# All context quantisation on one engine: 15 full and two half pieces move from ScalarE to VectorE

**Trace summary.** How to read it: one execution, slowest core, us unless ns; L and a number is a source line. 1 busy time by engine, 2 the same in 40 slices (tenths; PEclk the granted TensorE clock), 3 DMA queues, 4 the chain that set the end, 5 groups by cost and what they waited for, 6 DMA issues and landing times.

```text
span 584.8 us, 7745 instructions
## 1 busy us (share of the span) xinstructions
PE 552.7 (95%) x2939; PEld 441.3 (75%) x2939; DVE 337.6 (58%) x429; ACT 272.3 (47%) x338; POOL 40.1 (7%) x32
## 2 busy tenths in 40 slices
PE   0698889999999999999999999999999999999997
PEld 0343335888888888888888888888888888987885
DVE  4575578755766454764547645476095486587420
ACT  4696467443366443564435644345153263542310
POOL 5000000004300000000000000000000000019000
PEclk9998999999999999999999999999999999999999
DMA  8999999995754556445564454664158411968210
GB/s 353 424 420 422 421 413 363 312 361 177 255 176 145 188 172 198 161 143 189 170 197 162 143 190 169 201 229 151 66 192 310 145 40 46 323 245 260 100 37 36
DMA packets 55856, 127.30 MB, mean 218 GB/s; under 512 B 3608, under 2 KB 37400, under 8 KB 51224
## 3 DMA queue, kind: packets, MB, share of 16 engines
q1 hardware_dynamic: 55248, 122.78, 59.8%
q0 software_dynamic: 576, 4.19, 2.0%
q10 hardware_dynamic: 8, 0.00, 0.0%
HBM read 124.86 MB, written 2.10 MB: 217 GB/s over the span
## 4 chain that ended last, share of the span: by engine, by line
PE 84%; DMA 11%; SPq 2%; DVE 2%; ACT 1%; issue 0%; ACTq 0%; DVEq 0%
PE ps L1068 44%; PE ps L1088 20%; PE ps L1098 10%; DMA ctx_raw<-ctx_pieces 8%; DMA raw<-qkv_pieces 3%; PE ps L1161 1%; PE ps L1184 1%; PE ps L1171 1%; PE ps L1276 1%; SPq L265 1%; DVE rows L666 1%; PE ps L1024 1%; PE ps L985 1%; PE ps L993 1%; PE ps L1290 1%
## 5 line engine op out<-in xcount | busy, mean ns | idle before, releaser
L763 DVE TENSOR_TENSOR w_lo<-raw,w_hi 128x2048 fp32r<-128x2048 f32 x80 | 190.0, 2383 | 120.9 <-ACT w_hi L457 118.6
L457 ACT ACTIVATE w_hi<-raw 128x2048 fp32r<-128x2048 f32 (+1 forms) x80 | 148.2, 1856 | 183.6 <-PE ps L1068 114.0
L1068 PE MATMUL ps<-w_hi,xT 128*128 128x512 f32 x512 | 159.8, 392 | 1.2 <-ACT w_hi L443 0.6
L1088 PE MATMUL ps<-xT,w_hi 128*128 128x512 f32 x512 | 124.0, 394 | 0.0
L1068 PEld LDWEIGHTS ps<-w_hi,xT 128*128 128x128 f32 x512 | 95.6, 188 | 23.9 <-ACT w_hi L445 1.4
L1088 PEld LDWEIGHTS ps<-xT,w_hi 128*128 128x128 f32 x512 | 93.9, 188 | 19.8 <-issue 0.5
L1068 PE MATMUL ps<-w_lo,xT 128*128 128x512 f32 x256 | 97.7, 389 | 0.0
L1098 PEld LDWEIGHTS ps<-xT,w_lo 128*128 128x128 f32 x512 | 65.7, 191 | 2.5
L1098 PE MATMUL ps<-xT,w_lo 128*128 128x256 f32 x512 | 66.4, 283 | 0.0
L1068 PEld LDWEIGHTS ps<-w_lo,xT 128*128 128x128 f32 x256 | 48.1, 188 | 9.7
L1068 PE MATMUL ps<-w_hi,attT_hi 128*128 128x512 f32 x128 | 50.5, 395 | 0.0
(11 more groups left out here) (119 smaller groups left out, 388.8 us busy)
## 6 DMA issues: line engine op xcount, KB each, us to landing
raw<-qkv_pieces SPq DMA_DIRECT2D x96, 512.0 KB, 4.9
ctx_raw<-ctx_pieces SPq DMA_DIRECT2D x30, 1024.0 KB, 17.7
raw<-ow_pieces SPq DMA_DIRECT2D x32, 512.0 KB, 4.6
raw<-base_pieces SPq DMA_DIRECT2D x32, 512.0 KB, 4.8
x<-x_in SPq DMA_DIRECT2D x2, 1024.0 KB, 9.8
ctx_raw<-ctx_pieces SPq DMA_DIRECT2D x4, 512.0 KB, 17.4
out<-x SPq DMA_DIRECT2D x8, 256.0 KB, 4.1
raw<-aw_pieces SPq DMA_DIRECT2D x8, 136.0 KB, 2.2
```

Source lines behind the costliest of these rows:

```text
L457: act.activation(dst, src, ACT.Copy).then_inc(w_hi_ready, 1)
L763: dve.tensor_tensor(dst, src, hi, ALU.subtract).then_inc(w_ready, 1)
L1068: ins = pe.matmul(ps[:, first_bank + b, :], a[:, kt, tok], w[:, j, cols], start=kt == 0 and n == 0, stop=closes and kt == KT - 1 and n == ...
L1088: pe.matmul(ps[:, (SET_B if pair else SET_A) + t, :], w_hi[:, i, cols], xT[:, kt, :, :].rearrange("p a n -> p (a n)"), start=kt == 0, stop ...
```

**Timings so far.**

- median of 3 runs: 586.0 us (585.97 to 586.11)
- profiled execution, its own time: 586.55 us
- its span in the trace: 584.8 us
- PE busy over the span: 552.7 us (95%)
- DVE busy: 337.6 us (58%)
- ACT busy: 272.3 us (47%)
- chain that ended last, by engine: PE 84%, DMA 11%, SP's queue 2%, DVE 2%, ACT 1%

**Task.**

```python
x = x + xattn(layernorm(x), ctx_4096)      # x (2,128,2048), ctx_4096 (2,2048,2048), fp32
x = x + attn(layernorm(x))                 # 32 heads, qkv 2048x6144, output 2048x2048
x = x + ffn(layernorm(x))                  # base 2048x2048 plus top-2 of 8 rank-16 experts

def xattn(x1, x2):                         # both sides fake-quantised to 0..255
    q1 = (clip(round(x1 / s1 + z1), 0, 255) - z1) * s1
    q2 = (clip(round(x2 / s2 + z2), 0, 255) - z2) * s2
    return matmul(q1, q2)
```

**Patch.** DVE quantises every piece of the context, in the order of their numbers, with the instruction that it used for the odd ones. ACT's calls, and the function that they called, go. The even and the odd counters stay, so that PE and SP wait on the same counters as before. DVE's list of work becomes longer, with each even piece set ahead of the odd one beside it. Since ACT no longer counts the even pieces itself, it waits for their counter before it writes the first weights over the old context slots.

```diff
-            act.wait_ge(quant_ready, 1)
-
             ln_root(1, 0)
-            ctx_quantise(0)
             xq_scale_shift(0)
-            ctx_quantise(2)
             xq_copies(0)
             xq_sums(0)
-            ctx_quantise(4)
...
-            ctx_quantise(26)
-            ctx_quantise(28)
-            act.wait_ge(ctx_used, HALF_FROM - PIECES + 1)
-            for half in range(2):
-                act.wait_ge(ctx_half_in[0][half], 16)
-                act.activation(ctx_bytes[:, 2, half_of(half), 0], ctx_raw[:, CTX_SLOTS - 2, half_of(half)], ACT.Identity,
-                               scale=inv_s2[:, 0:1], bias=quant[:, 3:4]).then_inc(ctx_even, 1)
...
             act.wait_ge(ctx_odd, CTX_PIECES // 2 - 2)
+            act.wait_ge(ctx_even, CTX_PIECES // 2 - 2)
             split_v0(0)
...
                 dve.tensor_scalar(ctx_bytes[:, j, :, 0], ctx_raw[:, ctx_slot(c, j), :], inv_s2[:, 0:1],
-                                  quant[:, 3:4], ALU.mult, ALU.add).then_inc(ctx_odd, 1)
+                                  quant[:, 3:4], ALU.mult, ALU.add).then_inc(ctx_odd if j % 2 else ctx_even, 1)
...
             ln1_start(0)
+            ctx_quantise(0)
             ctx_quantise(1)
             ln1_affine(0)
+            ctx_quantise(2)
             ctx_quantise(3)
...
+            ctx_quantise(24)
             ctx_quantise(25)
             xT_rest(0, 0)
             x1_update(1, 1)
+            ctx_quantise(26)
             ctx_quantise(27)
+            ctx_quantise(28)
             ctx_quantise(29)
             x1_update(1, 2)
-            dve.wait_ge(ctx_used, CTX_PIECES - PIECES)
-            for half in range(2):
-                dve.wait_ge(ctx_half_in[1][half], 16)
-                dve.tensor_scalar(ctx_bytes[:, 3, half_of(half), 0], ctx_raw[:, CTX_SLOTS - 1, half_of(half)],
-                                  inv_s2[:, 0:1], quant[:, 3:4], ALU.mult, ALU.add).then_inc(ctx_odd, 1)
+            for last, quantised in enumerate((ctx_even, ctx_odd)):
+                dve.wait_ge(ctx_used, HALF_FROM + last - PIECES + 1)
+                for half in range(2):
+                    dve.wait_ge(ctx_half_in[last][half], 16)
+                    dve.tensor_scalar(ctx_bytes[:, 2 + last, half_of(half), 0],
+                                      ctx_raw[:, CTX_SLOTS - 2 + last, half_of(half)],
+                                      inv_s2[:, 0:1], quant[:, 3:4], ALU.mult, ALU.add).then_inc(quantised, 1)
```

More of the change, by code:

```diff
@@ L405, in _ @@
                .then_inc(quant_spread, 1)
-            act.wait_ge(quant_ready, 1)
             ln_root(1, 0)
-            ctx_quantise(0)
             xq_scale_shift(0)
-            ctx_quantise(2)
             xq_copies(0)
             xq_sums(0)
-            ctx_quantise(4)
             ln_root(2, 1)
-            ctx_quantise(6)
             add_row_term(0)
             xq_scale_shift(1)
-            ctx_quantise(8)
-            ctx_quantise(10)
             xq_sums(1)
-            ctx_quantise(12)
-            ctx_quantise(14)
             xq_copies(1)
             add_row_term(1)
-            ctx_quantise(16)
-            ctx_quantise(18)
             ln_root(3, 0)
-            ctx_quantise(20)
-            ctx_quantise(22)
-            ctx_quantise(24)
             xT_round(0, 0)
-            ctx_quantise(26)
-            ctx_quantise(28)
-            act.wait_ge(ctx_used, HALF_FROM - PIECES + 1)
-            for half in range(2):
-                act.wait_ge(ctx_half_in[0][half], 16)
-                act.activation(ctx_bytes[:, 2, half_of(half), 0], ctx_raw[:, CTX_SLOTS - 2, half_of(half)], ACT.Identity,
-                               scale=inv_s2[:, 0:1], bias=quant[:, 3:4]).then_inc(ctx_even, 1)
             def split_v0(j):
@@ L717, in _ @@
             ln1_start(1)
+            ctx_quantise(4)
             ctx_quantise(5)
@@ L720, in _ @@
             ln1_affine(1)
+            ctx_quantise(6)
             ctx_quantise(7)
             x1_update(0, 0)
+            ctx_quantise(8)
             ctx_quantise(9)
             ln1_quantise(1)
+            ctx_quantise(10)
             ctx_quantise(11)
@@ L727, in _ @@
             row_terms(1)
+            ctx_quantise(12)
             ctx_quantise(13)
             x1_update(0, 2)
+            ctx_quantise(14)
             ctx_quantise(15)
+            ctx_quantise(16)
             ctx_quantise(17)
@@ L734, in _ @@
             ln_start(3, 0)
+            ctx_quantise(18)
             ctx_quantise(19)
@@ L737, in _ @@
             normalise(0)
+            ctx_quantise(20)
             ctx_quantise(21)
             x1_update(1, 0)
+            ctx_quantise(22)
             ctx_quantise(23)
+            ctx_quantise(24)
             ctx_quantise(25)
```

**Estimate beforehand.** The prediction took the transfers to set the pace up to 98 us, with PE busy from there to the end. It added 0.4 us to 586.0 us for 586.4 us, between 585.5 and 588.0 us.

**Outcome.** New time over old: 1.0031, so close to no change.

The changed kernel took 588.28 us (median of 15 executions, 586.05 to 589.61), the kernel before 586.19 us in the same comparison (15 executions, 585.97 to 587.38). The ratio is 1.0031, with a 95% interval of 1.0023 to 1.0039: slower by about 0.3%.

A forecast was written before the change was run, and what follows sets the result against it.

The forecast's parts named there:

- the transfers set the pace: Up to 98 us: the stream of transfers goes on unbroken and the first weight block lands at 96.9 us as before.
- DVE's greater load: In the context's quantisation: 15 x 1.35 = 20.2 us more for DVE, besides two halves, none of it on the path.
- the place of the danger: Piece 26, behind other DVE work, ready near 81.5 instead of 78.8 us; PE's gap grows from 1.1 to nearly 4 us.
- the slow clock: Behind PE's gap at piece 26: half-speed matmuls may follow, costing some 1.7 us more.
- strongest way to be slower: Near 99 us: slow clock and DVE's late normalisation add up, PE idles over 1.5 us, about 588 us; slower overall 0.28.
- most of PE's delay is absorbed: PE's 1 to 2.5 us delay mostly vanishes waiting for weights until 97 us; 0 to 1 us passes through DVE's second normalisation.

**Why the prediction was wrong.**

**The measured cause.** The change made the kernel 0.3% slower (588.28 us against 586.19 us) through one of the 32 pieces of the context. Piece 26 stood behind two other jobs in DVE's list, and PE idled 3.5 us for it near 80 us instead of 1.1 us. Most executions (11 of 15) were long and show a lower mean clock; in the two long ones that were traced PE's clock fell to half for several matmuls right behind this gap, and DVE, which could begin its last work on the context only behind them, gave PE its next input too late. With that one piece given back to ScalarE the kernel took 586.42 us. In one comparison that piece alone, moved in the kernel before, took 587.81 us, as much as the whole change; with the gap filled by 15 useless matmuls the changed kernel took 586.92 us there, although the piece came no earlier. With DVE's list reordered behind the context, the gap left as it was, it took 586.48 us, beside 588.35 us for the change as it is.

**Right: the transfers set the pace and DVE's greater load doesn't stop them.** The prediction said the stream of transfers would go on unbroken and the first weight block land at 96.9 us. The last half was there at 96.85 us, and the other even pieces on DVE brought and cost nothing measurable (ratio 0.9998, interval 0.9989 to 1.0008, with only piece 26 undone).

**Right: the place of the danger.** It named piece 26, ready near 81.5 us, and a gap of nearly 4 us. The trace has 81.3 us and 3.52 us.

**Half right: the slow clock.** It said that half-speed matmuls may follow the gap and cost some 1.7 us. In a traced long execution of the changed kernel (588.22 us) three groups of four matmuls took 1.38, 1.71 and 1.36 us instead of 0.86, a loss of 1.9 us; this is called a shallow slow stretch here. In two other traces, of kernels with the same late piece, the stretch was deeper and cost 2.8 and 2.9 us. But the prediction treated the fall as a chance and priced the sum with little of it. In fact 11 of 15 executions took 587.46 us or more, all with a mean clock below 1.00: the long form was the likeliest case. The prediction's strongest way to be slower, the slow clock and DVE's late normalisation together at about 588 us, is the one that came, with PE idle for 1.0 us where it said over 1.5.

**Wrong, the step that failed: that most of PE's delay is absorbed while PE waits for the first weight block, so that only 0 to 1 us passes through DVE's second normalisation, and so 0.4 us in the sum.** DVE normalises the second of the two batches behind the context, and PE transposes what it gives. These transposes began 1.4 us late behind a shallow slow stretch (100.42 us instead of 99.00), and 2.4 us late behind a deep one (101.45 us, in the kernel before with piece 26 alone moved). PE itself could catch up: in the shallow case its first 24 weight matmuls ended only 0.2 us later (99.39 against 99.16 us), and in a deep one, where it did not have to wait for DVE, it began the transposes 1.2 us late. DVE doesn't catch up. Between the last context matmul and the transposes it has a fixed row of work, 93.26 to 100.37 us in the shallow case: the last chunk's update, statistics, the low parts of a weight piece (2.3 us) and the normalisation. The wait for the weight block doesn't shorten this row. Before the change the normalisation ended at 97.88 us and PE took it up at 99.07 us, 1.2 us to spare; in the changed kernel at full speed it ended at 98.68 us, and 0.3 us was left (timeline of the kernel before, then of the changed kernel):

```profile
96.53 1.35 DVE L619 TENSOR_SCALAR group<-x,mean_var,rstd 128x2048 f32<-128x2048 f32 x1
99.07 1.91 PE L1024 MATMUL ps<-ident,group 128*128 128x128 f32 x16
```

```profile
97.33 1.35 DVE L587 TENSOR_SCALAR group<-x,mean_var,rstd 128x2048 f32<-128x2048 f32 x1
99.00 1.91 PE L1009 MATMUL ps<-ident,group 128*128 128x128 f32 x16
```

The half pieces that also moved to DVE are enough for this shift of 0.8 us: with piece 26 back on ScalarE the row still began at 91.60 us, against 91.57 us in the changed kernel and 90.77 us before. The shallow slow stretch made the row 1.7 us later still; less the 0.3 us this gives the 1.4 us that came out. With the normalisation put ahead of the low parts, and a slow stretch still there in the trace, the median fell from 588.35 to 586.48 us on the same chip.

**What the level of the clock shows.** In the slow stretch a matmul of 512 columns takes 0.43 us, elsewhere 0.215 us: 1.2 and 2.4 GHz. The same program with the same gap of 3.52 us ran on at full speed in one execution and at half speed in another. The Trainium skill, "TensorE: Matmul & The Clock Gate", section "Part 1: The HAM clock gate", says that the lower level is the default and activity releases the higher one, and that the place of the switch differs from run to run because the monitor that sets the clock runs freely and isn't reset when the kernel starts. It says the latter of the rise of the clock; the two executions here differ in a fall, which fits, but no run here shows the reason.

Two things stay open. Whether the fall of the clock could have been forecast as the usual case from the profile before isn't shown; that profile had one fall, behind a gap of 2.1 us. Of the five traces with a gap of 3.5 to 3.7 us ahead of piece 26, four have slow matmuls behind it. And short executions still scatter between 586.0 and 587.4 us, in the kernel before too, with nothing in the traces that explains it.

**What to carry to other kernels.**

When work moves to an engine that runs its list in order, look for the one instruction that lands behind others and leaves TensorE idle for microseconds, and price the slow matmuls behind that gap as a likely case: here 11 of 15 executions were long. Then follow the delay past TensorE: what other engine must do after the last slow matmul, how long that row is, and how much slack its end had. Moving fifteen of the sixteen even pieces was harmless; a single one had to stay, or the normalisation had to move ahead of work that PE did not wait for yet.

**What the runs showed of the hardware.**

The same fall of the clock is free or dear by its place. In the kernel before, the matmuls ran at a granted clock of 0.66 between 55 and 60 us, and with piece 26 given back to ScalarE at 0.68 between 60 and 65 us; those executions took 586.55 and 586.45 us.

```profile
55.00:60.00 5.00, 5.00 (x17) 1.97 (x16) 3.89 (x7) 2.19 (x2) 0.00 (x0) 0.66 1.01 421
```

At 80 to 85 us, 0.70 went with 588.22 us (the changed kernel) and 0.52 with 589.19 us (the kernel before with piece 26 alone moved). And doing more work was faster: in one comparison 15 matmuls without any use made the changed kernel's median of 587.81 us into 586.92 us.
